# Two early additions on GpSimd, transposed probabilities, and two copies moved to ScalarE

**Profiler page.** The page is one execution under the profiler, slowest core; times in us unless marked ns, Lnnn a source line. Parts: engine busy times, 40 slices in busy tenths (PEclk is TensorE's granted clock), DMA queues, the critical chain, the costliest instruction groups (busy, mean ns, idle before and its releaser), DMA issues. The chain is left out here.

```text
span 1385.1 us, 18985 instructions
## 1 busy us (share of the span) xinstructions
PE 1202.6 (87%) x6034; PEld 928.1 (67%) x6034; DVE 979.5 (71%) x1885; ACT 628.3 (45%) x1136; POOL 326.5 (24%) x282
## 2 busy tenths in 40 slices
PE   0989999999999999878369889999974999999995
PEld 0656767676767576646137778888873787788873
DVE  6778696969696777443595965555544689999885
ACT  2124444343525344433174445555552566665552
POOL 3120413232131403030304343333312111111000
PEclk9999999999999999968658999999997999999997
DMA  4321222121212020200203201111015122222100
GB/s 134 122 62 61 61 77 61 55 82 46 79 59 76 22 70 17 76 16 0 88 0 123 92 31 61 62 61 58 4 24 136 51 57 76 79 83 83 35 16 31
DMA packets 55592, 84.08 MB, mean 61 GB/s; under 512 B 13004, under 2 KB 45788, under 8 KB 51188
## 3 DMA queue, kind: packets, MB, share of 16 engines
q1 hardware_dynamic: 48608, 75.12, 17.2%
q10 hardware_dynamic: 6932, 8.30, 1.8%
HBM read 74.75 MB, written 8.65 MB: 60 GB/s over the span
## 5 line engine op out<-in xcount | busy, mean ns | idle before, releaser
L1462 DVE TENSOR_TENSOR hid_lo<-hid,hid_hi 128x512 fp32r<-128x512 f32 x128 | 94.4, 742 | 99.1 <-ACT hid_hi L1373 98.8
L1372 ACT ACTIVATE hid<-bank 128x512 f32<-128x512 f32 x128 | 76.5, 597 | 129.7 <-PE bank L1298 129.7
L1315 PE MATMUL bank<-w2hi,hid_hi 128*128 128x256 f32 x512 | 130.0, 286 | 4.3 <-ACT hid_hi L1373 4.3
L1957 PE MATMUL bank<-hc_part,taps 128*128 128x512 f32 x504 | 132.5, 407 | 0.0
L1315 PE MATMUL bank<-w2lo,hid_hi 128*128 128x256 f32 x512 | 128.5, 284 | 0.0
L413 ACT ACTIVATE hid<-bank 128x512 f32<-128x512 f32 x64 | 38.2, 596 | 189.8 <-PE bank L747 186.6
L747 PE MATMUL bank<-hg_part,wproj 128*128 128x512 f32 x384 | 114.5, 433 | 8.2 <-DVE hg_part L586 4.3
L1957 PEld LDWEIGHTS bank<-hc_part,taps 128*128 128x128 f32 x504 | 93.6, 191 | 23.3 <-issue 3.2
L1315 PEld LDWEIGHTS bank<-w2hi,hid_hi 128*128 128x128 f32 x512 | 98.0, 191 | 15.3 <-ACT hid_hi L1373 7.6
L747 PE MATMUL bank<-du_part,wfc 128*128 128x512 f32 x384 | 105.8, 417 | 0.3 <-DVE mean_r L603 0.3
L747 PE MATMUL bank<-xa_part,w 128*128 128x512 f32 x384 | 100.9, 402 | 4.5 <-DVE xa_part L723 4.2
(11 more groups left out here) (262 smaller groups left out, 2661.5 us busy)
## 6 DMA issues: line engine op xcount, KB each, us to landing
w1raw<-in_L_ffn_w SPq DMA_DIRECT2D x8, 1024.0 KB, 5.8
w2raw<-in_L_ffn_w SPq DMA_DIRECT2D x8, 1024.0 KB, 4.7
w1e<-in_L_ffn_w SPq DMA_DIRECT2D x8, 1024.0 KB, 4.9
w2e<-in_L_ffn_w SPq DMA_DIRECT2D x8, 1024.0 KB, 4.8
places_b<-places SPq DMA_DIRECT2D x32, 256.0 KB, 4.7
xc<-in_xp SPq DMA_DIRECT2D x32, 129.0 KB, 2.2
xu<-in_xp SPq DMA_DIRECT2D x32, 128.0 KB, 2.3
xd<-in_xp SPq DMA_DIRECT2D x32, 128.0 KB, 2.2
```

The lines of the kernel that those rows point to most:

```text
L1315: nc.tensor.matmul(sums_of(place, i), hid_hi[:, g % 2, i * P:(i + 1) * P], wpart[:, c, :], start=c == 0 and i % 2 == 0 and wpart is w2hi, ...
L1372: nc.scalar.activation(hid[:, g % 2, :], bank[g % 2][:], ACT.Gelu_apprx_tanh)
L1462: nc.vector.tensor_tensor(hid_lo[:, g % 2, :], hid[:, g % 2, :], hid_hi[:, g % 2, :].bitcast(F32), ALU.subtract).then_inc(lo_ready, 1)
L1957: return nc.tensor.matmul(out, lhsT, rhs, start=start, stop=stop)
```

**Starting point.**

| what | value |
|---|---|
| time, median of 3 | 1390.16 us (1388.4 to 1391.16) |
| the profiled execution's own time, and its span | 1386.95 us, 1385.1 us |
| TensorE busy, share of the span | 1202.6 us, 87% |
| VectorE busy | 979.5 us, 71% |
| ScalarE busy | 628.3 us, 45% |
| GpSimd busy | 326.5 us, 24% |
| from 280 to 350 us: TensorE, VectorE, ScalarE, GpSimd busy | 66.50, 53.69, 29.39, 19.86 us of 70 |
| from 280 to 350 us: granted TensorE clock | 0.98 |
| transfers of the next x, from issue to landing | 2.2 to 2.3 us |

**Task.**

```python
x = x + L0_ffn(L0_cond(x))      # L0_cond: reaction-diffusion step on x (neighbour sums); L0_ffn: 8 experts, top 2
x = x + L1_ffn(L1_cond(x, id))  # L1_cond: a linear map per subject; L1_ffn: layer norm, 8 experts by block, gelu
x = x + L2_ffn(L2_cond(x, id))  # L2_cond: low-rank map; L2_ffn: each expert chooses its tokens
x = x + L3_ffn(L3_cond(x, id))  # L3_cond: adapter, layer norm; L3_ffn: quantized, with a convolution

# in L2_ffn
scores = jnp.einsum('ntd,de->nte', x, gate_w)
probs = jax.nn.softmax(scores, axis=-1)
probs = jnp.transpose(probs, (0, 2, 1))
g, m = jax.lax.top_k(probs, k)
```

**Change tried.** GpSimd's two additions for the next pair move from behind the power of the variance (`rstd`) to right behind the first small power of the iteration. The four products with the identity that turn the probabilities become transposes. The copy of `x1` to `xr` and that of the turned probabilities to `pt` move from VectorE to ScalarE, with a semaphore `xr_ready`; the first fill of `pt` falls away.

```diff
--- before.py
+++ after.py
@@ -219,6 +219,7 @@
         var_ready = sem("var_ready")
         rstd_ready = sem("rstd_ready")
         rdiag_ready = sem("rdiag_ready")
+        xr_ready = sem("xr_ready")
         rb_done = sem("rb_done")
         xs_ready = sem("xs_ready")
         xn_ready = sem("xn_ready")
@@ -334,7 +335,7 @@
                     load_expert(n)
 
             schedule(sp, body)
-            sp.wait_ge(pt_free, 16 * NP + 16)
+            sp.wait_ge(pt_free, 16 * NP)
             sp.wait_ge(x2_stored, 16 * NP)
 
         @block.gpsimd
@@ -352,6 +353,10 @@
 
                     pool.wait_ge(dm_ready, n + 1)
                     nc.gpsimd.tensor_tensor(small[:, 1, :], euler[:, 0:TILES], small[:, 0, :], ALU.pow).then_inc(ex_ready, 1)
+                    if not is_last(n):
+                        pool.wait_ge(x_in, X_IN * n + 2 * X_IN)
+                        nc.gpsimd.tensor_tensor(xu[:], xu[:], xd[:], ALU.add).then_inc(sums, 1)
+                        nc.gpsimd.tensor_tensor(tsum[:], xc[:, :, :, 0:S], xc[:, :, :, 2:S + 2], ALU.add).then_inc(sums, 1)
                 if j is not None:
 
                     for o in range(KD):
@@ -363,11 +368,6 @@
                 if j is not None:
                     pool.wait_ge(var_ready, j + 1)
                     nc.gpsimd.tensor_tensor(rstd[:], var[:], neghalf[:], ALU.pow).then_inc(rstd_ready, 1)
-                if n is not None and not is_last(n):
-
-                    pool.wait_ge(x_in, X_IN * n + 2 * X_IN)
-                    nc.gpsimd.tensor_tensor(xu[:], xu[:], xd[:], ALU.add).then_inc(sums, 1)
-                    nc.gpsimd.tensor_tensor(tsum[:], xc[:, :, :, 0:S], xc[:, :, :, 2:S + 2], ALU.add).then_inc(sums, 1)
                 if j is not None:
 
                     for o in range(KD):
@@ -447,11 +447,20 @@
                         hidden0(n, e)
                     if j is not None:
                         upper_part(j, e - 2)
+                        if e == 2:
+                            if l is not None:
+                                act.wait_ge(x2_ready, KD * l + KD)
+                            nc.scalar.copy(xr[:], x1[:]).then_inc(xr_ready, 1)
                 if j is not None:
                     for o in range(KD):
                         act.wait_ge(xs_ready, KD * j + o + 1)
                         nc.scalar.activation(xn_part[:, 0, o, :], cen[:, o, :], ACT.Identity, bias=ln_bias[:, o:o + 1])
                         nc.scalar.activation(xn[:, o, :], cen[:, o, :], ACT.Identity, bias=ln_bias[:, o:o + 1]).then_inc(xn_ready, 1)
+                if l is not None:
+                    act.wait_ge(pt_done, l + 1)
+                    if not is_first(l):
+                        act.wait_ge(pt_free, 16 * l)
+                    nc.scalar.copy(pt[:], bank[6][0:E, :]).then_inc(pt_ready, 1)
                 for e in range(5, E):
                     if n is not None:
                         hidden0(n, e)
@@ -595,7 +604,6 @@
                 nc.vector.tensor_copy(lang_f[:], lang_i[:]).then_inc(setup_v, 1)
                 dve.wait_ge(setup_v, 3)
                 nc.vector.tensor_scalar(lmask[:], lang_f[:], lrow[:, 0:1], None, ALU.is_equal).then_inc(setup_v, 1)
-                nc.vector.memset(pt[:], 0.0).then_inc(pt_free, 16)
                 dve.wait_ge(bgate_done, 1)
                 nc.vector.tensor_copy(turn_tt[:, 0:R], ident[0:R, 0:R])
                 nc.vector.tensor_copy(turn_tt[:, R:R + E], bank[2][0:R, 0:E]).then_inc(setup_v, 1)
@@ -617,6 +625,7 @@
                 if n is not None:
                     gating(n)
                 if l is not None:
+                    dve.wait_ge(xr_ready, l + 1)
                     for k in range(KD):
                         dve.wait_ge(og_ready, KD * l + k + 1)
                         nc.vector.tensor_tensor(x2[:, k, :], xr[:, k, :], og[:, k, :], ALU.add).then_inc(x2_ready, 1)
@@ -655,9 +664,6 @@
                 if j is not None:
                     dve.wait_ge(sq_ready, (KD + 1) * j + KD)
                     nc.vector.tensor_tensor(sq[:, 0, :], sq[:, 0, :], sq[:, 1, :], ALU.add).then_inc(sq_ready, 1)
-                    if l is not None:
-                        dve.wait_ge(x2_ready, KD * l + KD)
-                    nc.vector.tensor_copy(xr[:], x1[:])
                 if n is not None:
                     mixed(2)
                 if j is not None:
@@ -698,9 +704,6 @@
                     nc.vector.tensor_tensor(prest[:], prest[:], parts[1], ALU.subtract).then_inc(sstep, 1)
                     dve.wait_ge(sstep, SST * l + 7)
                     nc.vector.tensor_copy(parts[2], prest[:]).then_inc(sstep, 1)
-                    dve.wait_ge(pt_done, l + 1)
-                    dve.wait_ge(pt_free, 16 * l + 16)
-                    nc.vector.tensor_copy(pt[:], bank[6][0:E, :]).then_inc(pt_ready, 1)
                 if n is not None:
                     mixed(5)
                 if j is not None:
@@ -726,6 +729,8 @@
                 if n is not None:
                     dve.wait_ge(ot_done, n + 1)
                     dve.wait_ge(yres_ready, n + 1)
+                    if j is not None:
+                        dve.wait_ge(xr_ready, j + 1)
                     for k in range(KD):
                         nc.vector.tensor_tensor(x1[:, k, :].rearrange("p (q n) -> p q n", q=Q), yres[:, k, :, :],
                                                 bank[4 + k][:].rearrange("p (q n) -> p q n", q=Q), ALU.add).then_inc(x1_ready, 1)
@@ -881,7 +886,7 @@
                     pe.wait_ge(pr_ready, l + 1)
                     pe.wait_ge(x2t_ready, 2 * l + 2)
                     for i in range(TILES):
-                        m = mm(bank[6][0:E, i * P:(i + 1) * P], sc[:, i, :], ident[:], True, True)
+                        m = nc.tensor.transpose(bank[6][0:E, i * P:(i + 1) * P], sc[:, i, :], ident[:])
                     m.then_inc(pt_done, 1)
                 if n is not None:
                     expert0(n, 4)
```

**Estimate beforehand.** TensorE was taken to set the pace in layers 0 and 1, so waits removed and added were counted: 10 + 2.5 - 1.5 = +11 us, or 1401 us. The prediction was 1400 us, range 1385 to 1411.

**After the run.** Change in run time: +0.77%.

The changed kernel took 1400.78 us, median of 4 runs (1395.0 to 1402.46), against 1389.28 us before, median of 4. The ratio is 1.0077 with a 95% interval of 1.0048 to 1.0105: slower by 0.8%. The profiled execution is the fastest of the four, 1395.0 us with a span of 1392.9 us; the profiled one before took 1386.95 us with a span of 1385.1 us.

The account below looks back on a forecast made before the run.

Parts of the forecast that it names:

- VectorE is held by GpSimd's additions, small operations too, so x2 comes late: In GpSimd's 5.88 us gap: gating and x2 additions wait for both additions, then y's residues; x2 ends near 305.7, not 299.86.
- TensorE would wait about 4 us for x2: At TensorE's need for the second x2 addition at 301.71: its 1.85 us slack is overrun, giving a wait of about 4 us.
- The gains were put at 2.0 us per iteration, 1.5 us for rdiag and the casts and 0.5 us for the transposes: At rdiag, the casts behind it and the turning of probabilities: shorter TensorE waits and four transposes for eight matmuls save 2.0 us.
- Net +2 us in each of five iterations: In each of five full iterations: 4.0 us of new waiting less 2.0 us of gains, 10 us slower in all.
- The second iteration was to lose 2.5 us: In the second iteration: a net loss of about 2.5 us, counted apart from the five full iterations.
- The iterations that have only the transposes were to gain 1.5 us in all: In iterations where only the transposes apply: a total of -1.5 us.
- The copies that leave VectorE save little: Where the copies stood on VectorE: moving them saves little, as VectorE has slack there; no size given.

**Why the prediction was right in the sum and not in every term.**

The main cause of the outcome is the early place of GpSimd's two additions, which fall on VectorE's gating. With only the additions moved the kernel took 1402.46 us, 0.71% more than before (interval 0.46% to 0.96%); with everything but the additions changed it took 1390.41 us, the same as before within the noise (ratio 0.9985, 0.9969 to 1.0002); the whole change took 1400.78 us. The prediction was 1400 us, from a net of +2 us in each of five iterations, +2.5 us in the second and -1.5 us in those that have only the transposes.

*VectorE is held by GpSimd's additions, small operations too, so x2 comes late.* This step held. In the fifth iteration a pair of products of 128x32 took 2.50 us where it takes 0.29 us alone, the next operation 1.82 us instead of 0.19 us, and a cast 1.28 us instead of 0.18 us, each ending with the operation of GpSimd that it ran into. That it is the additions' hold on VectorE and not GpSimd being busy was tried: with a power of 4.16 us in the place of the additions, and these late, the same products took 0.29 us, and six iterations took 439.13 us, against 439.03 us without the power and 450.65 us with the additions early. Of the hold the Trainium skill, page "SBUF — State Buffer", section "Who interferes with whom", says that an operation of VectorE with two inputs in SBUF and one of GpSimd that reads SBUF shut each other out, the later one waiting until the earlier is done; the products agree with it, 2.50 us against an addition of 2.41 us. By that rule the power, which reads SBUF too, would have held them as well; there the trace and the Trainium skill differ, and the 0.29 us decide.

*TensorE would wait about 4 us for x2.* It waited 3.58 us in four of the five iterations. In the first of the five it waited 2.35 us, since there the last cast of the gating started 0.13 us ahead of the residue of y and slipped through; in the fifth iteration, for one, it started 0.02 us behind it and took 1.28 us.

*The prediction had no term for what follows the wait.* This is the term that was missing. After 3.5 us without work TensorE's granted clock was 0.55 of the full one in the next 3.3 us, so mostly the lower level of 1.2 GHz, and the low-rank product took 3.38 us instead of 1.88 us. From the end of the product ahead of the wait to the first gate product the fifth iteration took 10.32 us, against 5.09 us before: 5.23 us more, of which 3.58 us are the wait and 1.50 us the slower product. In the iteration ahead of it the slow stretch was longer and the loss 6.27 us. The Trainium skill, page "TensorE: Matmul & The Clock Gate", section "What's actually happening", has the low clock as the state of rest, from which activity frees the engine; the windows agree, with 1.00 ahead of the wait and 0.55 behind it. Where the wait was 2.35 us the product took 1.93 us, and the iteration lost nothing (73.24 us against 74.07 us).

*The gains were put at 2.0 us per iteration, 1.5 us for rdiag and the casts and 0.5 us for the transposes.* The first term was too small and the second failed. From the end of the product ahead of rdiag's to the attention product TensorE took 8.38 us in the fifth iteration against 11.06 us before, a gain of 2.68 us. With only the additions moved the stretch took 8.37 us, with everything but the additions changed 11.03 us: all of the gain is that rdiag and the casts are free of the additions, and none is the transposes'. They were done in 0.60 us where the matmuls took 1.04 us, but TensorE then waited for VectorE's part of the next gated product, 0.36 us with the whole change and 0.58 us with the additions late. In the fifth iteration the gain from the first gate product on was larger still, 3.36 us (21.41 us against 24.77 us), because the kernel before has a stretch of low clock of its own there (granted 0.67 from 306.9 to 312 us; its first gated products took 2.93 us, after the change 1.67 us): part of the clock's cost was only moved. In the iteration ahead of it, where the slow stretch after the change went on into the gated products and the kernel before had none, the gain was 1.94 us.

*Net +2 us in each of five iterations.* Against the same iteration before they came to -0.83, +4.32, +1.86, +3.67 and +0.36 us, 9.38 us in all where 10 were forecast. The sum came out by luck. With the wait of 3.58 us and the gain of 2.68 us as measured, an iteration would have lost only about 0.9 us; the slower product that was missing made up for the gain that was put too low. One iteration escaped, and the seventh lost only 0.36 us because the kernel before had more low clock in it (75.56 us there, 73.3 to 74.1 us in the other four).

*The second iteration was to lose 2.5 us.* This step failed: from GpSimd's first small power in it to the opening of the third it took 67.54 us, against 67.86 us before. The next x landed there only after the gating had ended (81.37 us), and the additions ran from 82.96 us; VectorE's gating was not touched. The residue of y came late instead, and TensorE waited 0.29 and 0.98 us for it.

*The iterations that have only the transposes were to gain 1.5 us in all.* This step failed where it can be read: the eighth iteration took 70.29 us against 70.25 us before. The first draining one took 63.12 us against 65.45 us, but without the transposes and with the additions moved 64.80 us, and with the transposes and the additions late 64.53 us; no run ties this difference to the transposes.

*The copies that leave VectorE save little.* This held: with everything but the additions changed the third to the sixth iteration took 294.75 us together, against 295.42 us before, so copies and transposes together gave 0.67 us in four iterations.

What stays open is the rest of the median. The profiled execution took 1395.0 us and the other three about 1400 to 1402 us, with mean granted clocks of 0.926 to 0.930 against 0.934. That more of their iterations fell into the slow stretch is likely from these clocks, but no trace of such an execution was taken.

**What to carry to other kernels.**

An idle gap of one engine is not free room for work if another engine's chain of small operations runs beside it: look at what VectorE does in the gap before an addition of GpSimd is put there, and whether the longest wait on TensorE hangs on that. The same two additions beside VectorE's long operations cost TensorE about 2.7 us per iteration, and beside the gating chain a wait of 3.58 us and the slower product behind it. A saving on TensorE counts only until its next wait: the 0.44 us of the transposes went into a wait for VectorE. Price a new wait on TensorE with the clock behind it: a wait of 2.35 us cost no more than itself, one of 3.58 us cost another 1.5 to 1.8 us in the next product.

**What the runs showed of the hardware that was not expected.**

- A power on GpSimd, with both inputs and the output in SBUF, does not hold VectorE: under one of 4.16 us the operations of VectorE took 0.29, 0.19 and 0.69 us, as without it. An addition of 128x1024 (2.41 us) holds an operation of 128x32 to its end.
- When one addition of GpSimd follows another without a gap, one small operation of VectorE gets through between them and the next is held again (300.64 and 303.18 us in the fifth iteration). In the fourth iteration the pair of products started 0.04 us behind the first addition and took 4.24 us, to the end of the second. So the chain lost nearly the whole length of the additions: from the products to the end of the next operation 4.36 us in the fifth iteration, against 0.52 us before, beside additions of 4.30 us.
- Whether a cast of 0.18 us starts 0.13 us ahead of GpSimd's operation or 0.02 to 0.13 us behind it went with a wait of TensorE of 2.35 us or of 3.58 us, and, with the clock behind it, with an iteration of 73.24 us or of 75.90 to 77.66 us.
